# First and second biases of the routed experts: from rank-16 matmuls to a VectorE add and an addition to the residual

## The diff under test

For each tile, the two first-bias matmuls and the second-bias matmul go, and so do the split table, `chosen` and GpSimd's `pick`. The first biases are replicated over all 128 partitions by one DMA (128 x 8 x 1024 float32, 4.19 MB) issued ahead of the weights. VectorE loads the expert's number into a register, adds the bias row at that offset to the PSUM result, writes `z`, and clips `z` in place of PSUM. The second biases are weighted by each token's shares and added to the residual `X` once, by 16 transposes, 16 matmuls and 16 VectorE adds that are issued after the slots are known, while GpSimd spreads the rows. Several routing buffers move into `Y`, and the result row has 3 buffers instead of 4.

```diff
-                sp.dma_start(row_lane[:], tile_index_d[0:2 * E, NE:NE + 4]).then_inc(params_in, 16)
-                for s in range(2):
-                    sp.dma_start(bias_raw[s * E:s * E + E, 0:2 * I1], b1_d).then_inc(params_in, 16)
-                    sp.dma_start(bias_raw[s * E:s * E + E, 2 * I1:], b2_d).then_inc(params_in, 16)
+                sp.dma_start(b2[:], b2_d).then_inc(params_in, 16)
+                sp.dma_start(b1[:], b1_d.rearrange("(a e) n -> a e n", a=1).broadcast_to([P, E, 2 * I1])).then_inc(w_in, 16)
...
-                st.after(high_part(nc, bias_bits[:], bias_raw[:]))
-                st.after(nc.vector.tensor_scalar(bias_odd[:], bias_raw[:], row_lane[:, 1:2], None, ALU.mult))
-                st.after(nc.vector.scalar_tensor_tensor(bias_row[:], bias_bits[:].bitcast(F32), row_lane[:, 2:3], bias_odd[:], ALU.mult, ALU.add))
...
-                st.after(nc.vector.tensor_scalar(chosen[:], tile_at[0:2 * E, :], row_lane[:, 0:1], None, ALU.is_equal))
+                for s, dst in ((0, weight), (1, second)):
+                    ins = nc.vector.tensor_tensor(dst[:], hot[:, s], row[:, :, s, D + 1:D + 2].broadcast_to([P, NT, E]), ALU.mult)
+                st.after(ins)
+                nc.vector.tensor_tensor(weight, weight, second, ALU.add).then_inc(weight_ready, 1)
+                dv.wait_ge(x_added, 1)
+                for t in range(NT):
+                    dv.wait_ge(bias_done, t // 8 + 1)
+                    src = bank[(t // 2) % 4 + (0 if t < 8 else 4)][:, D * (t % 2):D * (t % 2) + D]
+                    nc.vector.tensor_tensor(X[:, t, :], X[:, t, :], src, ALU.add)
...
+                pe.wait_ge(weight_ready, 1)
+                for b in range(B):
+                    for i in range(TB):
+                        ins = nc.tensor.transpose(bank[b][0:E, P * i:P * i + P], weight[:, TB * b + i, :], ident[:])
+                    ins.then_inc(weight_turned, 1)
+                pe.wait_ge(wt_ready, B)
+                for t in range(NT):
+                    dst = bank[(t // 2) % 4 + (0 if t < 8 else 4)][:, D * (t % 2):D * (t % 2) + D]
+                    ins = nc.tensor.matmul(dst, wt[:, t, :], b2[:], start=True, stop=True)
...
-        NX, NY = 8, 4
+        NX, NY = 8, 3
...
-                nc.gpsimd.tensor_copy(pick[i % 4][:], chosen[:, i:i + 1].broadcast_to([2 * E, P])).then_inc(pick_ready, 1)
...
-                pe.wait_ge(pick_ready, i + 1)
-                for half, done, read in ((0, glu_done, glu_ready), (1, lin_done, lin_ready)):
+                for half, done in ((0, glu_done), (1, lin_done)):
                     if i >= 2:
-                        pe.wait_ge(read, i - 1)
+                        pe.wait_ge(biased, 2 * (i - 2) + half + 1)
                     dst = bank[2 * half + i % 2][:]
                     for k in range(KD):
-                        nc.tensor.matmul(dst, xt[i % 2][:, k, :], w1[:, bass.ds(expert[i], 1), k, half, :], start=k == 0, stop=False)
-                    nc.tensor.matmul(dst, pick[i % 4][:], bias_row[:, I1 * half:I1 * half + I1], start=False, stop=True).then_inc(done, 1)
+                        ins = nc.tensor.matmul(dst, xt[i % 2][:, k, :], w1[:, bass.ds(expert[i], 1), k, half, :],
+                                               start=k == 0, stop=k == KD - 1)
+                    ins.then_inc(done, 1)
...
-                    nc.tensor.matmul(dst, ht[i % 2][:, j, :], w2[:, bass.ds(expert[i], 1), j, :], start=j == 0, stop=False)
-                nc.tensor.matmul(dst, pick[i % 4][:], bias_row[:, 2 * I1:], start=False, stop=True).then_inc(downed, 1)
+                    ins = nc.tensor.matmul(dst, ht[i % 2][:, j, :], w2[:, bass.ds(expert[i], 1), j, :], start=j == 0, stop=j == J - 1)
+                ins.then_inc(downed, 1)
...
             def clip(i):
...
-                nc.vector.tensor_scalar(glu[i % 2][:], bank[i % 2][:], LIMIT, None, ALU.min).then_inc(glu_ready, 1)
...
-                nc.vector.tensor_scalar(lin[i % 2][:], bank[2 + i % 2][:], LIMIT, -LIMIT, ALU.min, ALU.max).then_inc(lin_ready, 1)
+                e = dv.value_load(tile_int[0:1, i:i + 1], min_val=0, max_val=E - 1)
+                for half, done in ((0, glu_done), (1, lin_done)):
+                    dv.wait_ge(done, i + 1)
+                    if i >= 2:
+                        dv.wait_ge(lin_ready if half else glu_ready, i - 1)
+                    nc.vector.tensor_tensor(z[i % 2][:, half, :], bank[2 * half + i % 2][:],
+                                            b1[:, bass.ds(e, 1), I1 * half:I1 * half + I1].rearrange("p e n -> p (e n)"),
+                                            ALU.add).then_inc(biased, 1)
+                    dv.wait_ge(biased, 2 * i + half + 1)
+                    if half == 0:
+                        if i >= 2:
+                            dv.wait_ge(gated_ready, i - 1)
+                        nc.vector.tensor_scalar(glu[i % 2][:], z[i % 2][:, 0, :], LIMIT, None, ALU.min).then_inc(glu_ready, 1)
+                    else:
+                        if i >= 2:
+                            dv.wait_ge(hid_ready, i - 1)
+                        nc.vector.tensor_scalar(lin[i % 2][:], z[i % 2][:, 1, :], LIMIT, -LIMIT, ALU.min, ALU.max).then_inc(lin_ready, 1)
```

More of the change, by code:

```diff
@@ L1704, in moe_ffn @@
     LIMIT, ALPHA = 7.0, 1.702
-    NB = 2 * I1 + D
     with ExitStack() as ctx:
@@ L1712, in moe_ffn @@
         w2 = sb("w2", [P, E, J, D])
-        bias_row = sb("bias_row", [2 * E, NB], F32R)
+        b1 = sb("b1", [P, E, 2 * I1])
+        b2 = sb("b2", [E, D])
         tile_at = sb("tile_at", [P, NE])
         tile_int = sb("tile_int", [P, NE], I32)
-        chosen = sb("chosen", [2 * E, NE])
         params_in, w_in = sem("mf_params_in"), sem("mf_w_in")
@@ L1728, in moe_ffn @@
             tile_index = tmp("tile_index", [P, NE])
-            row_lane = tmp("row_lane", [2 * E, 4])
             gw = tmp("gw", [P, KD, E])
             gb = tmp("gb", [P, E])
[L1732 to L1735, removed]
             ms = tmp("ms", [P, NT])
@@ L1740, in moe_ffn @@
             tt = tmp("tt", [P, KD, 2, S])
+            square = tt[:, 0, :, 0:D]
             logits = tmp("logits", [P, NT, E])
@@ L1747, in moe_ffn @@
             share = tmp("share", [P, NT, 2])
-            hot = tmp("hot", [P, 2, NT, E])
-            mask = tmp("mask", [P, NT, E])
-            run = [tmp(f"run{j}", [P, NT, E]) for j in range(2)]
             count = tmp("count", [P, E])
@@ L1755, in moe_ffn @@
             ends = [tmp(f"ends{j}", [P, E]) for j in range(2)]
-            slot = tmp("slot", [P, NT, E])
-            slot_hot = tmp("slot_hot", [P, 2, NT, E])
             slot_at = tmp("slot_at", [P, 2, NT])
             slot_int = tmp("slot_int", [P, 2, NT], I32)
-            past = tmp("past", [P, NE, E])
+            flat_y = Y[:].rearrange("p t d -> p (t d)")
+            wt = flat_y[0:E, 0:2048].rearrange("p (t n) -> p t n", n=P)
+            weight = flat_y[:, 2048:2176].rearrange("p (t e) -> p t e", e=E)
+            second = flat_y[:, 2176:2304].rearrange("p (t e) -> p t e", e=E)
+            hot = flat_y[:, 2304:2560].rearrange("p (s t e) -> p s t e", s=2, e=E)
+            mask = flat_y[:, 2560:2688].rearrange("p (t e) -> p t e", e=E)
+            run = [flat_y[:, 2688 + 128 * j:2688 + 128 * j + 128].rearrange("p (t e) -> p t e", e=E) for j in range(2)]
+            slot = flat_y[:, 2944:3072].rearrange("p (t e) -> p t e", e=E)
+            slot_hot = flat_y[:, 3072:3328].rearrange("p (s t e) -> p s t e", s=2, e=E)
+            past = flat_y[:, 3328:3328 + NE * E].rearrange("p (t e) -> p t e", e=E)
             stepped = sem("mf_stepped")
@@ L1768, in moe_ffn @@
             slot_ready, x_added = sem("mf_slot_ready"), sem("mf_x_added")
+            weight_ready, weight_turned, wt_ready = sem("mf_weight_ready"), sem("mf_weight_turned"), sem("mf_wt_ready")
+            bias_done = sem("mf_bias_done")
             block = inner.enter_context(nc.Block())
@@ L1818, in _ @@
                     ins.then_inc(tn_ready, 1)
-                dv.wait_ge(params_in, 16 * 11)
-                st.after(high_part(nc, bias_bits[:], bias_raw[:]))
-                st.after(nc.vector.tensor_scalar(bias_odd[:], bias_raw[:], row_lane[:, 1:2], None, ALU.mult))
-                st.after(nc.vector.scalar_tensor_tensor(bias_row[:], bias_bits[:].bitcast(F32), row_lane[:, 2:3], bias_odd[:], ALU.mult, ALU.add))
+                dv.wait_ge(params_in, 16 * 7)
                 dv.wait_ge(logits_done, 1)
@@ L1833, in _ @@
                 st.after(nc.vector.tensor_copy(picked[:], best_at[:, :, 0:2]))
+                dv.wait_ge(tn_copied, B)
+                dv.wait_ge(x_added, 1)
                 lanes = lane[:].unsqueeze(1).broadcast_to([P, NT, E])
@@ L1837, in _ @@
                 st.after(ins)
-                nc.vector.tensor_tensor(mask[:], hot[:, 0], hot[:, 1], ALU.add).then_inc(mask_ready, 1)
+                nc.vector.tensor_tensor(mask, hot[:, 0], hot[:, 1], ALU.add).then_inc(mask_ready, 1)
```

(65 more changed lines are left out.)

## The computation

```python
logits = t @ gate_w + gate_b
top_v, top_i = jax.lax.top_k(logits, K)
probs = jax.nn.softmax(top_v, axis=-1)
w = jnp.zeros((T, E), t.dtype).at[jnp.arange(T)[:, None], top_i].set(probs)
def body(acc, ew):
    w1, b1, w2, b2, we = ew
    h = _swiglu(t @ w1 + b1)        # 1024 -> 512
    y = h @ w2 + b2
    return (acc + we[:, None] * y, None)
```

## Baseline

| what | value |
|---|---|
| median of 3 runs | 2855.21 us (2853.51 to 2859.76) |
| profiled execution | 2852.78 us, span 2851.0 us, mean granted TensorE clock 0.881 |
| busy, share of the span | PE 81%, VectorE 65%, ScalarE 48%, GpSimd 29% |
| matmuls of the first bias, `L2003` | 78, from 1064.1 to 1346.9 us, 491 ns each |
| matmuls of the second bias, `L2020` | 39, from 1078.9 to 1356.6 us, 378 ns each |

### Profiler output for the unedited kernel

The page is one execution under the profiler, slowest core; times in us unless marked ns, Lnnn a source line. Parts: engine busy times, 40 slices in busy tenths (PEclk is TensorE's granted clock), DMA queues, the critical chain, the costliest instruction groups (busy, mean ns, idle before and its releaser), DMA issues. The chain is left out here.

```text
span 2851.0 us, 49739 instructions
## 1 busy us (share of the span) xinstructions
PE 2307.2 (81%) x15191; PEld 1891.2 (66%) x15195; DVE 1847.7 (65%) x4896; ACT 1362.9 (48%) x3261; POOL 819.9 (29%) x1251
## 2 busy tenths in 40 slices
PE   2699776699998619999479999887995769999945
PEld 1578555599996505555369999664553669998822
DVE  4388427688887623333538888756773768888867
ACT  2132114477774302222247777423771557776423
POOL 0253003322224341111113222435651342222500
PEclk9699757799999759999789999997997879999968
DMA  5700000000000420110201100000000000000010
GB/s 129 232 4 0 5 3 16 8 16 15 13 9 17 156 99 30 36 36 27 80 19 39 37 31 25 18 16 1 2 1 19 1 12 16 15 11 25 1 31 30
DMA packets 70495, 91.25 MB, mean 32 GB/s; under 512 B 12195, under 2 KB 51315, under 8 KB 70342
## 3 DMA queue, kind: packets, MB, share of 16 engines
q1 hardware_dynamic: 66934, 79.98, 9.1%
q0 software_dynamic: 3408, 9.34, 0.9%
HBM read 72.63 MB, written 27.16 MB: 35 GB/s over the span
## 5 line engine op out<-in xcount | busy, mean ns | idle before, releaser
L1318 PEld LDWEIGHTS bank<-ca_v_all,ca_c_prob_t 128*128 128x128 f32 x2560 | 348.3, 193 | 12.9 <-DVE ca_c_prob_t L1443 1.1
L1375 ACT ACTIVATE ca_c_prob<-ca_c_logit_neg,ca_c_max_h 128x128 f32<-128x128 f32 (+3 forms) x512 | 288.1, 563 | 140.1 <-DVE ca_c_max_h L1424 133.6
L1318 PE MATMUL bank<-ca_v_all,ca_c_prob_t 128*128 128x64 f32 x2560 | 350.7, 268 | 0.4 <-DVE ca_c_prob_t L1443 0.3
L1424 DVE CUSTOM_DVE_ANT_0 ca_c_logit_neg<-bank,ca_c_bias,ca_c_null_h 128x128 f32<-128x128 f32 (+3 forms) x512 | 279.2, 545 | 37.3 <-PE bank L1307 36.6
L1443 DVE COPY ca_c_prob_t<-bank 128x128 f32<-128x128 f32 (+3 forms) x512 | 251.0, 490 | 66.8 <-PE bank L1331 48.7
L1331 PE MATMUL bank<-ident,ca_c_prob 128*128 128x128 f32 x1280 | 231.4, 279 | 2.7 <-ACT ca_c_prob L1375 2.7
L1306 PE MATMUL bank<-ca_kt_high,ca_c_qt 128*128 128x128 f32 (+3 forms) x512 | 204.6, 400 | 0.0
L1239 POOL TENSOR_TENSOR ca_c_q_row<-ca_heads,ca_c_q_bits 128x256 fp32r<-128x256 f32 x128 | 93.2, 728 | 329.9 <-DVE ca_c_q_bits L75 262.5
L1318 PEld LDWEIGHTS bank<-ba_v_all,ba_c_prob_t 128*128 128x128 f32 x1280 | 173.3, 192 | 6.0 <-DVE ba_c_prob_t L1443 0.6
L1375 ACT ACTIVATE ba_c_prob<-ba_c_logit_neg,ba_c_max_h 128x128 f32<-128x128 f32 (+3 forms) x256 | 144.1, 563 | 68.3 <-DVE ba_c_max_h L1424 65.3
L1318 PE MATMUL bank<-ba_v_all,ba_c_prob_t 128*128 128x64 f32 x1280 | 174.6, 267 | 0.2 <-DVE ba_c_prob_t L1443 0.2
(11 more groups left out here) (511 smaller groups left out, 6387.8 us busy)
## 6 DMA issues: line engine op xcount, KB each, us to landing
bias_copies<-bias_tables SPq DMA_DIRECT2D x2, 5120.0 KB, 31.7
ca_c_bias<-bias_copies SPq DMA_DIRECT2D x32, 256.0 KB, 2.6
mf_w<-c_mlp_w SPq DMA_DIRECT2D x16, 512.0 KB, 10.8
sorted_rows<-Y SPq DMA_DIRECT2D x1, 5031.0 KB, 19.9
mf_x_row<-sorted_rows SPq DMA_DIRECT2D x39, 129.0 KB, 2.1
mf_w<-L_ffn_mlp_w SPq DMA_DIRECT2D x8, 512.0 KB, 11.7
mf_w<-out_rows SPq DMA_DIRECT2D x4, 1024.0 KB, 9.4
ba_c_bias<-fside_16xSxS SPq DMA_DIRECT2D x16, 256.0 KB, 2.8
```

Source lines behind the costliest of these rows:

```text
L1318: ins = nc.tensor.matmul(bank[4 + blk % 2][:, DH * r:DH * r + DH], prob_t[:, u % 2, P * c:P * c + P], v, start=c == 0, stop=c == r)
L1375: nc.scalar.activation(prob[:, u % 4, 0:wd], logit_neg[:, u % 4, 0:wd], ACT.Exp, bias=max_h[j][:, n:n + 1], scale=-1.0, accum_out=sum_h[j] ...
L1424: nc.vector.tensor_tensor_reduce(out=logit_neg[:, u % 4, 0:wd], in0=score_bank[u % 3][:, 0:wd], in1=bias_of(j, r), scale=-(dh ** -0.5) if ...
```

## On the chip

Run time went down by 2.5%.

The changed kernel takes 2782.12 us (median of 4 runs, 2778.63 to 2788.51) against 2854.89 us before: a ratio of 0.9746, with a 95% interval of 0.9729 to 0.9762. The forecast was 2813 us, so the direction was right and the gain, 72.8 us, well above the 42 us forecast. The profiled execution took 2778.63 us, its span 2776.9 us.

A forecast was written before the change was run, and what follows sets the result against it. TensorE was taken as the limit while tiles run; turns falling from 7.52 to 6.37 us save 44.9 us over 39 tiles, less about 3 us of costs, some 42 us: 2813 us, range 2804 to 2823.

The forecast's parts named there:

- TensorE as the limit: While the tiles run, TensorE sets the pace: busy 100.00 of 100 us, against 36.40 for VectorE and 27.67 for ScalarE.
- The price of a bias matmul: In TensorE's tile stream: 0.42 us twice and 0.31 us once, 1.15 of 7.52 us a turn, 44.9 us over 39 tiles.
- VectorE's turn: Per tile, two more VectorE passes over 128x512; six passes at 692 ns take 4.15 us, fitting into 6.37 us.
- strongest way to a slower kernel: Register load and waits stretch VectorE's 4.15 us to some 8, losing 0.5 us a turn: about 2875 us; slower: chance 0.04.
- The costs ahead of the tiles: Before the tiles, second-bias work and table transfers fall in idle time; VectorE's adds may delay GpSimd's spreading a microsecond or two.
- the 12 us forecast: Ahead of the tiles, the 4.19 MB table's DMA at about 337 GB/s takes some 12 us of transfers.
- the longer chain of the last tile: At the last tile, the longer chain from product to hidden tile adds about 1.4 us, once.

## Looking back

### Why the direction was right and the size was not

**TensorE as the limit: right.** The forecast rested on a TensorE that was busy 100 of 100 us while the tiles ran, with VectorE at 36. After the change TensorE is at 100 still and VectorE at 60, and the turn of a tile (TensorE's work between the same matmul of two successive tiles) fell from 7.52 to 5.82 us. 39 turns give 66 us, and the routed stage fell by 65.8 us.

**The price of a bias matmul: the step that failed.** The forecast took it from a bias matmul's start to the next matmul's start, 0.42 us twice and 0.31 us once, 1.15 us a turn. That distance is not the price. With the three bias matmuls left out of the kernel before and nothing else touched, the turn fell by 1.70 us, to the 5.82 us of the changed kernel, and the kernel took 2790.9 us against 2860.4. The term was too small by 0.55 us a turn, 21 us over 39 tiles, and this is the main cause of the miss.

What those 1.70 us hold: the columns alone are small. A first-bias matmul of 512 columns is recorded at 491 ns and a second of 256 at 378 ns, so 256 columns take 113 ns, about one cycle of 2.4 GHz each at the granted clock of 1.00; by this estimate the 1280 columns of a turn are 0.53 us (0.57 at the recorded 113 ns). The other 1.17 us, 0.39 for each bias matmul, are no columns. The forecast's intervals held some 0.62 of them, and 0.55 lay outside: ahead of the bias's start, where the load path stood idle, or behind the next one's, where a group of four passes is recorded at 1.98 us after a bias and at 1.88 without one (1202.43 and 1200.19 us). How they split between the two is not shown. The same reading goes wrong the other way too: with the bias padded to 128 rows, start to next start is 0.63 us for a first bias (1151.59 to 1152.22) and 0.31 for the second (1155.70 to 1156.01), 1.57 us in all, for three matmuls that lengthen the turn by 0.57.

**What those 1.17 us are: the passage between 128 and 16 rows.** Ahead of a 16-row first-bias matmul the weight load path stood idle for 0.76 us, against 0.24 us between two float32 loads of 128 rows. Besides the row count, the bias differs from its neighbours in its format, fp32r among float32, and a bias matmul could have a fixed cost. Four altered forms of the kernel before separate these: without the bias matmuls (2790.9 us), with their rows padded to 128 by zeros (2808.5), with plain float32 in place of fp32r (2922.5), and with the three moved side by side (2829.4), each against 2860.4 us. In plain float32 each bias matmul goes in two passes, 0.43 us each for 512 columns and 0.21 for 256, 2.14 us a turn. The granted clock is 1.00 in all of these turns:

| bias matmuls of a tile | turn, us | above the turn without them | columns and passes | rest |
|---|---|---|---|---|
| none | 5.82 | 0 | 0 | 0 |
| 16 rows, fp32r, apart (the kernel before) | 7.52 | 1.70 | 0.53 | 1.17 |
| 128 rows, fp32r, apart | 6.39 | 0.57 | 0.53 | 0.04 |
| 16 rows, float32, apart | 9.09 | 3.27 | 2.14 | 1.13 |
| 16 rows, fp32r, side by side | 6.80 | 0.98 | 0.53 | 0.45 |

The rest vanishes when the rows are made like the neighbours', although the format still differs; it stays when only the format is made like theirs; and it falls to about one of three when the three stand together. So it belongs to the change in the number of rows, about 0.4 us for one way there and back, and not to fp32r nor to the matmul as such. What the array does in that time is not shown. The Trainium skill has a sentence that fits, in "TensorEngine Tiling (Array Packing)", Key Properties: "Mode switching requires drain". The 0.76 us of idle ahead of the 16-row load agrees in kind; the sentence gives no price, and whether a 16-row matmul puts the array into another mode by itself, no run here shows.

**VectorE's turn: fits, with more room than forecast.** Six passes of 692 ns, 4.15 us, were set against a turn of 6.37 us. They take 3.6 us (two adds and two joins at 0.69, two clips at 0.43), since a clip that reads SBUF takes 427 ns where the one that read PSUM took 692. The Trainium skill says in "VectorE: DVE Perf Modes", under the perf-mode tier table, that a float32 `tensor_scalar` runs at twice the rate out of SBUF but not out of PSUM; the two durations agree in direction, but their ratio is 1.6 and not 2. The forecast's strongest way to a slower kernel, a register load and waits that stretch VectorE's turn to some 8 us, did not come: VectorE still waits for TensorE, 77.0 us ahead of 74 adds, some 2 us a turn.

**The costs ahead of the tiles: expected at a few us, not there.** GpSimd's 32 row scatters run from 1006.1 to 1045.7 us after and from 1012.4 to 1051.9 before, 39.6 and 39.5 us; VectorE's second-bias adds, from 1015.9 to 1025.0 us, lie within and delay nothing that can be seen. The tiles begin 97.2 us after the stage's start in the changed kernel (957.4 to 1054.6) and 97.4 before (963.6 to 1061.0), so the 4.19 MB table, the second-bias matmuls and the adds are hidden there. The table took 12.8 us from issue to landing, as the 12 us forecast. Together with the longer chain of the last tile some 3 us had been taken off for these, a tenth of the miss.

**What is left.** The turns explain 66 of 72.8 us, and the miss of 31 us is 21 from the price of the bias matmuls, 3 from costs that did not show, and some 7 outside the stage. Without those 7 the kernel would have come to about 2789 us, still below the forecast range of 2804 to 2823. A second comparison of the same kernel gave 66.6 us, with the stage again at 349.0 us. The 6 us ahead of the stage in the first pair of traces were seen once more in the start of the stage but not in the medians; their cause was not found. Without the routed stage, the two traces of the changed kernel span 2427.8 and 2430.5 us, and the five of the other kernels 2435.7 to 2443.1: scatter or a small gain elsewhere, the runs don't say which.

### What to carry to other kernels

The price of an instruction in a pipelined TensorE stream is the difference in the spacing of the whole group with and without it, weight loads included. Read the idle time ahead of its load too: the distance to the next start was too small here for a 16-row matmul and too large for a 128-row one. A low-rank matmul in a stream of full-height ones can cost more in passages than in columns. If it can't go to another engine, pad its rows with zeros (here the stage fell by 43 us, the median by 52 of 2860) or put all such matmuls side by side (the stage by 27, the median by 31); both are a few lines.

### What the runs showed of the hardware

- One way from 128 rows to 16 and back cost 0.38 to 0.45 us beyond the columns, at a granted clock of 1.00, whether one matmul of 16 rows stood between or three; padded to 128 rows, the three of a turn cost 0.04 us together beyond theirs.
- fp32r among float32, with equal rows, cost nothing that can be seen: the load path's idle time is 0.24 us at either.
- On the way back to 128 rows the next load came 1.05 us after the bias's load behind two float32 passes of 512 columns, and 0.42 us behind one fp32r pass; the difference is about that of the passes, so it waited for them in both.
- A clip of 128x512 float32 took 692 ns out of PSUM and 427 ns out of SBUF.
